# Taking a step's variance between the two halves of the last step's normalisation in a message-passing loop

## What was changed

In a step of the slot loops VectorE's instruction for the variances of this step is issued after the first half of the normalisation of the last step, where it was issued after both halves. In step 8 the two overflow weights that stood between the normalisation and the variances stay ahead of the variances, so that they too now come between the halves. No instruction is added or taken away.

```diff
                     if step:
                         normalise(step - 1, 0)
-                        normalise(step - 1, 1)
                     if step == 8:
                         weigh_overflow(range(4, 6))
                     variances(step)
+                    if step:
+                        normalise(step - 1, 1)
                     if picks:
                         dve.wait_ge(sem["gathered"], (gathers + step) * 2 + 2)
                         pick(g, step + 2)
```

## The program it belongs to

```python
m_j = jnp.einsum('bnd,do->bno', node_features, W1[:D])
m_i = jnp.einsum('bnd,do->bno', node_features, W1[D:])
pre = m_j[:, None, :, :] + m_i[:, :, None, :] + b1
msg = jax.nn.gelu(_layernorm(pre, g1, be1), approximate=False)
agg = jnp.einsum('bijo,bij->bio', msg, adjacency)
```

## Baseline

| what | value |
|---|---|
| time, median of 3 runs | 480.93 us (480.83 to 482.85) |
| the profiled execution | 482.67 us, its slowest core's span 480.9 us |
| spans of the 8 cores | 471.1 to 480.9 us |
| PE (TensorE matmul) busy | 368.9 us (77%) |
| DVE (VectorE) busy | 358.3 us (75%) |
| ACT (ScalarE) busy | 273.1 us (57%) |
| POOL (GpSimd) busy | 201.1 us (42%) |
| variances (line 1446) | 22 of them, between 153.2 and 387.8 us |

### Its profile

How to read it: one execution, slowest core, us unless ns; L and a number is a source line. 1 busy time by engine, 2 the same in 40 slices (tenths; PEclk the granted TensorE clock), 3 DMA queues, 4 the chain that set the end, 5 groups by cost and what they waited for, 6 DMA issues and landing times.

```text
span 480.9 us, 8736 instructions; the slowest of 8 cores (471.1 to 480.9 us)
## 1 busy us (share of the span) xinstructions
PE 368.9 (77%) x2867; PEld 321.7 (67%) x2867; DVE 358.3 (75%) x1216; ACT 273.1 (57%) x734; POOL 201.1 (42%) x177
## 2 busy tenths in 40 slices
PE   1624176479697899795874969999789986699997
PEld 1424122368695799685443869998579975589996
DVE  3849868968998899788999699976898746852111
ACT  4632096599306784445865765435687539666431
POOL 6104105540542797541497212212399643682110
PEclk9975555679689899897787979999999998599999
DMA  7996000000101120000000000003422000000001
GB/s 138 40 240 155 26 0 1 0 0 8 46 0 63 50 67 24 8 2 0 1 1 0 2 0 2 1 2 101 149 66 67 3 5 1 1 1 2 1 0 45
DMA packets 20875, 15.86 MB, mean 33 GB/s; under 512 B 3984, under 2 KB 17936, under 8 KB 20816
## 3 DMA queue, kind: packets, MB, share of 16 engines
q1 hardware_dynamic: 20816, 15.16, 13.9%
HBM read 13.97 MB, written 1.18 MB: 32 GB/s over the span
## 4 chain that ended last, share of the span: by engine, by line
PE 46%; DVE 27%; ACT 8%; DVEq 5%; issue 5%; DMA 4%; SPq 3%; POOL 2%; ACTq 0%
PE n_bank_d L2034 6%; PE n_bank_b L2011 4%; PE n_bank_d L2243 4%; PE n_bank_d L2244 4%; PE n_bank_d L2242 4%; PE n_bank_c L2011 3%; DMA all_W<-in_L_gnn_W 3%; PE n_bank_c L2244 2%; PE n_bank_c L2243 2%; PE n_bank_c L2242 2%; DVE n_bank_a L1450 2%; PE n_bank_a L2058 2%; PE n_bank_d L2041 2%; PE n_bank_b L2021 1%; PE n_bank_b L2372 1%
## 5 line engine op out<-in xcount | busy, mean ns | idle before, releaser
L563 POOL TENSOR_TENSOR v_prstd<-v_pvar,all_neg_half 128x8 f32<-128x8 f32 x22 | 39.6, 1800 | 45.3 <-DVE v_pvar L1446 45.3
L657 POOL TENSOR_TENSOR v_fT_low<-v_fT_whole,v_fT 128x256 fp32r<-128x256 f32 (+1 forms) x26 | 21.6, 832 | 66.9 <-ACT v_fT L837 66.7
L1864 DVE TENSOR_TENSOR v_sd_low<-v_sd_whole,v_sd 128x512 fp32r<-128x512 f32 x16 | 14.0, 880 | 37.8 <-ACT v_sd L822 37.7
L557 POOL TENSOR_TENSOR v_diag<-v_value,all_ident 128x512 f32<-128x512 f32 x40 | 41.3, 1050 | 1.6 <-PE n_bank_d L2041 1.6
L2034 PE MATMUL n_bank_d<-v_diag,v_msg 128*128 128x128 f32 x320 | 39.8, 278 | 0.0
L2242 PE MATMUL n_bank_c<-all_l_w,v_fT 128*128 128x256 f32 x112 | 39.3, 351 | 0.0
L891 ACT ACTIVATE v_msg<-n_bank_a 128x512 f32<-128x512 f32 x44 | 24.8, 591 | 24.9 <-PE n_bank_a L2058 21.2
L2034 PEld LDWEIGHTS n_bank_d<-v_diag,v_msg 128*128 128x128 f32 x320 | 37.6, 192 | 0.4
L2244 PE MATMUL n_bank_c<-all_l_w,v_fT_low 128*128 128x256 f32 x112 | 32.6, 291 | 0.0
L2243 PE MATMUL n_bank_c<-v_l_w_low,v_fT 128*128 128x256 f32 x112 | 32.5, 290 | 0.0
L1450 DVE SCALAR_TENSOR_TENSOR n_bank_a<-n_bank_b,v_prstd,all_bc_L_gnn_g 128x128 f32<-128x128 f32 x96 | 26.0, 350 | 5.0 <-POOL v_prstd L563 3.8
(11 more groups left out here) (388 smaller groups left out, 1289.4 us busy)
## 6 DMA issues: line engine op xcount, KB each, us to landing
v_spread<-slot_rows SPq DMA_DIRECT2D x20, 256.0 KB, 3.2
v_adj<-in_adj SPq DMA_DIRECT2D x8, 256.0 KB, 6.8
v_adj_l<-in_adj SPq DMA_DIRECT2D x8, 256.0 KB, 3.8
v_ring<-in_x SPq DMA_DIRECT2D x2, 512.0 KB, 10.0
out_x<-v_xout SPq DMA_DIRECT2D x8, 128.0 KB, 2.1
v_wu<-in_L_gnn_wu SPq DMA_DIRECT2D x4, 192.0 KB, 3.1
v_spread<-over_rows SPq DMA_DIRECT2D x2, 256.0 KB, 3.2
all_W<-in_L_gnn_W SPq DMA_DIRECT2D x2, 128.0 KB, 12.6
```

The costliest lines, as they stand in the source:

```text
L557: nc.gpsimd.tensor_tensor(diag[step % 2][:, some], value[:, some, rank:rank + 1].broadcast_to((P, HALF, D)), ident[:].rearrange("p (a d) - ...
L563: nc.gpsimd.tensor_tensor(prstd[:, step % 2], pvar[:], minus_half, ALU.pow).then_inc(sem["prstd_ready"], 1)
L657: return nc.gpsimd.tensor_tensor(low, whole, high, ALU.subtract)
```

## Timing with the edit

Change in run time: +1.0%.

The changed kernel took 485.33 us, the median of three runs (484.62 to 487.82), against 480.88 us before; a fourth, in which the cores of one die ran at a lower clock, is left out here as in every comparison below. The ratio is 1.0105, with a 95% interval of 1.0059 to 1.0151: slower by about 5 us, where 481.2 us were forecast. In the profiled executions all eight cores show it: from the first statistics of a slot loop to the end of its last normalisation the first loop took 55.0 us for 52.4 and the second 53.4 for 51.6, as means of the 8 cores. The two loops are 4.4 us longer together, which is nearly the whole loss.

What follows compares the result with a forecast made beforehand. Usual steps were taken as bound by a new ring through ScalarE's squares (4.17 us) and TensorE's work (about 4.1 us). Fourteen usual steps at +0.01 us and two loop ends gave about +0.3 us: 481.2 us, range 478.9 to 483.4.

Steps and rivals of the forecast that it cites:

- The usual steps: Usual steps of the slot loops: period stays at 4.1 to 4.2 us, the wait only changing its name; +0.01 us each.
- one ring: Usual step, between VectorE and GpSimd: sets the 4.15 us period; the change takes out 1.04 us, leaving only 3.1 us.
- The overflow step: Step 8: second half of the normalisation lands over 2 us later, delaying picks some 0.8 us, perhaps 0.3 us reaching TensorE.
- The loop's end: Last step of each slot loop: the last variance may come up to 1 us earlier.
- The sum: Whole kernel: fourteen usual steps at +0.01 us and two loop ends give about +0.3 us, 481.2 us.
- The rival: Hand-offs cost 0.15 us more in 14 steps, overflow step's late end passes through: some 3 us, 484 us; slower 0.17.

## Looking back

### Why the prediction was wrong

It forecast hardly any change, 481.2 us within 478.9 to 483.4; the kernel took 485.33 us, for 480.88 before. The main cause is one that the forecast did not have: the moved variance brought VectorE's last two weights for the nodes' overflow beside two diagonals that GpSimd writes, where they took 2.19 us for 0.73. That is 1.46 us in each of the two slot loops, 2.9 of the 4.4 us by which the loops grew.

**The usual steps: right.** The forecast was that the variance, once freed from one ring (GpSimd's power), would be held by another: VectorE's second half of the normalisation now stands behind the variance, which waits for ScalarE's squares, which wait for the gather, which waits for a new seed, which waits for that second half one step earlier. It estimated 4.17 us a step for 4.15; the trace shows 4.19, with VectorE waiting 0.48 us for the squares. With the new order in steps 1 to 6 alone the ratio to the kernel before was 1.0010 (0.9973 to 1.0047).

**The overflow step: the term that failed.** The prediction saw that in step 8 the second half of the normalisation lands late, and put down 0.8 us of delay for VectorE, of which 0.3 us would reach TensorE. In that sum VectorE's last two overflow weights cost what they cost before, 0.73 us; it did not ask what they would now run beside. They cost 2.19. Half a normalisation of 1.04 us between the variance and the weights moved them out of the time in which GpSimd computes its power, beside which they are quick, and into the time in which it writes two diagonals. The 16 weights of a core took 11.5 us for 5.7 on all eight cores. For the four of step 7 the delay was hidden in VectorE's waits for the gather and the squares; for the last two of step 8, 1.46 us came through to TensorE in each loop: the last two aggregations ahead of the loop's branch (the last step stands behind a branch on the number of slots) were 5.70 us apart for 4.06. Two runs show that the clash is the cause. With the changed order kept, and GpSimd's diagonals beside the weights cut to 8 of their 128 columns, the 16 weights fell back to 5.7 us, the last aggregations to 4.24 us apart in both loops, and the ratio to before from 1.0105 to 1.0026 (0.9989 to 1.0062). With nothing cut, but the last two weights taken ahead of the variance, where GpSimd writes no diagonal, the last aggregations were 4.18 us apart. The new order in steps 7 and 8 alone gave 1.0118. Without the clash the forecast of this step was about right: with the cut diagonals TensorE's four aggregations up to the branch took 0.31 us more than before in the second loop and 0.44 in the first, for the 0.3 that were put down.

The Trainium skill bears on this. Its page "SBUF — State Buffer", section "Who interferes with whom", says that VectorE's tensor-scalar operations can take a second port for speed, that this pair of ports is also GpSimd's only one, and that whichever instruction comes first holds it to its end while the other stands still. For the diagonals the trace agrees: they began at 377.23 and ended at 379.34 us, the weights began at 377.29 and ended at 379.48. For GpSimd's power it does not: before the change the power ran from 378.36 to 380.17 us, and the two weights that began inside it, at 378.99, took their usual 0.73 us. So by the measurement it matters which instruction of GpSimd stands beside the weights. That a port is what the two share is the Trainium skill's statement; the runs show only that the weights are slow when GpSimd writes full diagonals beside them.

**The loop's end: the gain did not pass on.** The prediction had the last variance up to 1 us earlier. Counted from the end of the last aggregation ahead of the branch it came earlier by 0.5 us in the first loop (1.37 us for 1.91) and by 0.1 in the second (0.84 for 0.97), as means of the 8 cores. But the second half of a normalisation now stands behind it, and the loops' ends took 6.41 us for 6.09 and 4.94 for 5.10: nothing was gained, and 0.2 us lost in both together. With the new order in steps 9 and 10 alone the ratio was 1.0040 (1.0009 to 1.0071), about 1.9 us; in the whole change the loops' ends do not show such a loss, and where it arises is open.

**The sum.** The terms did not give the +0.3 us that was put down for the whole: fourteen usual steps at 4.17 us for 4.15 are 0.28 us (it wrote 0.01 us a step) and two overflow steps at 0.3 us are 0.6, together 0.9 us, less a gain at the loops' ends for which it gave no figure. Even so, 0.9 us would have left the time within its range; the clash of 2.9 us did not. Of the 4.4 us of the loops some 1.5 are left beside the clash: about 0.7 is the delay of the overflow steps that was foreseen, about 0.4 the longer usual steps and 0.2 the loops' ends.

**The rival was half right.** The strongest way to slower was put at 484 us, from longer hand-offs in each step and a late end of VectorE's step 8. The hand-offs cost some 0.03 us a step, not 0.15; the late end of step 8 did pass through, and by more than the price it was given, since its work had itself become slower.

### What to carry to other kernels

When an instruction is moved, price not only the waits but what each neighbour will now run beside: a VectorE operation that is quick beside one instruction of GpSimd can be slow beside another, as the weights were with 0.73 us beside the power and 2.19 beside diagonals, and the sum of busy time over unchanged instructions shows it at once. Before a reorder, set the two engines' rows side by side from a common event and add the delay to one of them: here 0.89 us plus half a normalisation gave 1.91 us, and the diagonals began at 1.85. And where an engine hands two halves on, a wait that is put between them delays the second: the wait of 0.60 us before the variance of the overflow step could be seen before the change, and the later second half cost TensorE 0.3 to 0.4 us a loop even without the clash.

### What the runs showed that was not expected

- GpSimd is slowed as well: its power of 128 x 8 values takes 1.64 us in the last two steps, where VectorE has no pick or weight beside it, 1.80 us beside a pick and 2.04 us beside picks and step 7's weights before the change.
- Behind the branch at the end of a loop TensorE stands for 1.2 to 3.15 us, by core and kernel, with the work the same. The long stands go with the loading of instructions: over both loops of all kernels and cores, TensorE stood for 1.65 us on average (1.23 to 2.55) in the 94 cases in which one of the instruction queues carried one block of 16 KB from 2 us ahead of the end of the last aggregation to 1.2 us behind it, and for 2.73 us (2.24 to 3.15) in the 34 in which it carried two. In the second loop there were two on 7 of the 8 cores in the kernel with the weights taken earlier, and on 7 with the old order in steps 7 and 8; on none before and after the change. That the second block is the cause was not tried.
- On some cores TensorE's granted clock falls behind this stand, before the change (on one core in the second loop) as after it (on three): the 16 overflow matmuls took 5.21 us on the slowest core after the change, with a granted clock of 0.69 over them, and 3.62 us on a core at full clock. On the first TensorE had stood for 1.50 us and then, behind one matmul, for 0.37; on the second for 1.27 and 0.34 without a fall. This scatter, 1.6 us on one core and not on the next, adds to the spread of the times; what decides it was not tried.

Two stretches of core 3 and then of core 2 after the change, the view by windows (stretch, length, busy us and instructions of each engine, granted clock, DMA share, GB/s):

```profile
390.00:392.00 2.00, 2.00 (x6) 1.61 (x6) 0.98 (x4) 0.00 (x0) 0.80 (x1) 0.58 0.00 0
```

```profile
388.00:390.00 2.00, 2.00 (x11) 1.77 (x10) 1.94 (x8) 0.14 (x1) 2.00 (x3) 1.00 0.00 0
```

In two microseconds TensorE gets through 6 of the matmuls at a granted clock of 0.58, which is for the most part the lower of its two levels (1.2 GHz), and through 11 at full clock (2.4 GHz).
